# Graph attention: the closing normalisation moved into the loop over groups of edges

### Which function is being tuned?

```python
alpha = ex / (denom[dst] + SOFTMAX_EPS)
msg = xp[src] * alpha[:, :, None]
out = jax.ops.segment_sum(msg, dst, num_segments=N).reshape(N, HEADS * HEAD_DIM)
mu = out.mean(axis=-1, keepdims=True)
var = ((out - mu) ** 2).mean(axis=-1, keepdims=True)
out = (out - mu) * jax.lax.rsqrt(var + LN_EPS) * ln_w + ln_b
out = jax.nn.elu(out)
return out + x            # x1 in the kernel
...
x = _layernorm(x + _L1_gnn_ref(x, ...), axis=-1)   # so 2 * x1 + elu(...), normalised again
```

### What does the change do?

`attend_in_order` divides, normalises and stores each 128-row window itself, from the PSUM bank in which it was summed, and `end_attention` is called only in the other branch (not run with these inputs). The work of group g - 1 lies in iteration g, on VectorE in two blocks behind `logits(g+1)`, with `prepare(g+2)` between them; ScalarE takes the square roots, the ReLU and exponential of the ELU and the last scaling. The bank is now free when `pre` of its group is made (`pre_done`), not when it was copied. The two loads of edge data become one, x1 rows are loaded per group, and 128x256 results are stored to the output instead of 128x264 sums to the table.

```diff
+                def load_x(g, b, first):
+                    if not first:
+                        wait_alone(sp, pre_done, g - 1)
+                    at = start_of(g)
+                    sp.dma_start(x_rows[:, b % 2], x1[bass.ds(at, WINDOW), :]).then_inc(x_in[b % 2], 16)
...
-                                pe.wait_ge(copied, g - 1)
+                                pe.wait_ge(pre_done, g - 1)
...
+                def root(ready):
+                    act.wait_ge(var_done, ready)
+                    nc.scalar.activation(std[:], mean_var[:, :, 1], ACT.Sqrt, bias=c["ln_eps"][:]).then_inc(std_done, 1)
+                def powers(g, b):
+                    act.wait_ge(normed, g + 1)
+                    nc.scalar.activation(low[:], psum_a[b % 2][:, 0:FEAT], ACT.Relu, scale=-1.0, bias=below_one[:])\
+                        .then_inc(low_done, 1)
+                    act.wait_ge(low_done, g + 1)
+                    nc.scalar.activation(power[:], low[:], ACT.Exp, scale=-1.0).then_inc(power_done, 1)
+                def results(g, b, free):
+                    act.wait_ge(bias_done, g + 2)
                     if not free:
                         act.wait_ge(stored, 16 * (g - 1))
-                    nc.scalar.activation(agg_s[:, b % 2], psum_a[b % 2][:, 0:WIDE], ACT.Copy).then_inc(copied, 1)
+                    nc.scalar.activation(res[:, b % 2], pre[:, b % 2], ACT.Identity, scale=rstd[:, 1:2],
+                                         bias=bias[:]).then_inc(res_done, 1)
...
+                        if has(i, b, -1):
+                            root(2 * g - 1)
+                            if has(i, b, -2):
+                                results(g - 2, (b - 2) % TURN, not has(i, b, -4))
+                            powers(g - 1, (b - 1) % TURN)
...
+                def rows_of(b):
+                    return psum_a[b % 2][:, 0:FEAT]
+                def denominators(g, b):
+                    dve.wait_ge(copied, g + 1)
+                    nc.vector.tensor_scalar(inv[:, 0], psum_a[b % 2][:, FEAT:WIDE], SOFTMAX_EPS, None, ALU.add)\
+                        .then_inc(inv_part, 1)
+                def invert(g):
+                    dve.wait_ge(inv_part, g + 1)
+                    nc.vector.reciprocal(inv[:, 1], inv[:, 0]).then_inc(inv_done, 1)
+                def divide(g, b):
+                    dve.wait_ge(inv_done, g + 1)
+                    x = rows_of(b).rearrange("p (h d) -> p h d", h=HEADS)
+                    nc.vector.tensor_tensor(x, x, inv[:, 1].unsqueeze(2).to_broadcast([P, HEADS, HEAD_DIM]),
+                                            ALU.mult).then_inc(divided, 1)
+                def spreads(g, b, n):
+                    if n == 0:
+                        dve.wait_ge(divided, g + 1)
+                        nc.vector.bn_stats(stats[:, 0], rows_of(b)).then_inc(stat_done, 1)
+                    else:
+                        dve.wait_ge(pre_done, g + 1)
+                        nc.vector.bn_stats(stats[:, 1], pre[:, b % 2]).then_inc(stat_done, 1)
+                def moments(g, n):
+                    wait_alone(dve, stat_done, 2 * g + n + 1)
+                    nc.vector.bn_aggr(mean_var[:, n], stats[:, n]).then_inc(var_done, 1)
+                def invert_roots(g):
+                    dve.wait_ge(std_done, g + 1)
+                    nc.vector.reciprocal(rstd[:], std[:]).then_inc(rstd_done, 1)
+                def centre(g, b):
+                    nc.vector.scalar_tensor_tensor(out=rows_of(b), in0=rows_of(b), scalar=mean_var[:, 0, 0:1],
+                                                   in1=ln_w[:], op0=ALU.subtract, op1=ALU.mult).then_inc(centred, 1)
+                def shift_mean(g):
+                    dve.wait_ge(rstd_done, g + 1)
+                    nc.vector.scalar_tensor_tensor(out=bias[:], in0=mean_var[:, 1, 0:1], scalar=-1.0,
+                                                   in1=rstd[:, 1:2], op0=ALU.mult, op1=ALU.mult)\
+                        .then_inc(bias_done, 1)
+                def norm(g, b):
+                    dve.wait_ge(centred, g + 1)
+                    nc.vector.scalar_tensor_tensor(out=rows_of(b), in0=rows_of(b), scalar=rstd[:, 0:1], in1=ln_b[:],
+                                                   op0=ALU.mult, op1=ALU.add).then_inc(normed, 1)
+                def elu(g, b):
+                    dve.wait_ge(power_done, g + 1)
+                    nc.vector.scalar_tensor_tensor(out=rows_of(b), in0=rows_of(b), scalar=-1.0, in1=power[:],
+                                                   op0=ALU.max, op1=ALU.add).then_inc(elu_done, 1)
+                def add_x(g, b, times):
+                    dve.wait_ge(elu_done, g + 1)
+                    dve.wait_ge(x_in[b % 2], times)
+                    nc.vector.scalar_tensor_tensor(out=pre[:, b % 2], in0=x_rows[:, b % 2], scalar=2.0, in1=rows_of(b),
+                                                   op0=ALU.mult, op1=ALU.add).then_inc(pre_done, 1)
...
+                        prepare(1, 1, 0, True)
                     for b in range(TURN):
                         g = TURN * i + b
                         if not has(i, b, 0):
                             break
                         more = has(i, b, 1)
                         after, after_i = (b + 1) % TURN, i + (b + 1) // TURN
-                        if more:
-                            prepare(g + 1, after, after_i, not has(i, b, 1 - TURN))
+                        before, past = (b - 1) % TURN, has(i, b, -1)
                         weigh(g, b, 0)
                         if more:
                             find_ends(g + 1)
                         weigh(g, b, 1)
                         if more:
                             chain(g + 1, after, False)
-                        if has(i, b, -1):
+                        if past:
                             fall(g, b)
                         weigh(g, b, 2)
-                        if has(i, b, -1):
+                        if past:
                             scale_carry(g)
                         if more:
                             maxima(g + 1)
                         weigh(g, b, 3)
+                        if past:
+                            denominators(g - 1, before)
                         if more:
                             logits(g + 1, after, False)
+                        if past:
+                            invert(g - 1)
+                            divide(g - 1, before)
+                            spreads(g - 1, before, 0)
+                            moments(g - 1, 0)
+                        if has(i, b, 2):
+                            prepare(g + 2, (b + 2) % TURN, i + (b + 2) // TURN, not has(i, b, 2 - TURN))
+                        if past:
+                            invert_roots(g - 1)
+                            centre(g - 1, before)
+                            shift_mean(g - 1)
+                            norm(g - 1, before)
+                            elu(g - 1, before)
+                            add_x(g - 1, before, 16 * (2 * i + (b + 1) // 2))
+                            spreads(g - 1, before, 1)
+                            moments(g - 1, 1)
...
-        end_attention(nc, io, c, heads, x1, out)
+            end_attention(nc, io, c, heads, x1, out)
```

More of the change, by code:

```diff
@@ L1758, in attend_edges, with attend_in_order @@
         rounds(nc, c, one_round)
-def attend_in_order(nc, io, c, xpa, att, sums):
+def attend_in_order(nc, io, c, xpa, att, x1, out_dram):
     LINE = TILES + 2
@@ L1770, in attend_in_order @@
     with Phase(nc, "ord") as ph:
-        ids = ph.sb("ids", [P, TURN, 2 * TILES], I32)
-        near = ph.sb("near", [P, TURN, 2, TILES], I32)
+        meta = ph.sb("meta", [P, TURN, 4 * TILES], I32)
+        ids = meta[:, :, 0:2 * TILES]
+        near = meta[:, :, 2 * TILES:].rearrange("p b (d k) -> p b d k", d=2)
         ai = ph.sb("ai", [WINDOW, TURN, HEADS])
@@ L1803, in attend_in_order @@
         carry = ph.sb("carry", [1, WIDE])
+        ln_row = ph.sb("ln_row", [1, 2 * FEAT])
+        ln_w = ph.sb("ln_w", [P, FEAT])
+        ln_b = ph.sb("ln_b", [P, FEAT])
+        below_one = ph.sb("below_one", [P, 1])
+        x_rows = ph.sb("x_rows", [P, 2, FEAT])
+        inv = ph.sb("inv", [P, 2, HEADS])
+        stats = ph.sb("stats", [P, 2, 6])
+        mean_var = ph.sb("mean_var", [P, 2, 2])
+        std = ph.sb("std", [P, 2])
+        rstd = ph.sb("rstd", [P, 2])
+        pre = ph.sb("pre", [P, 2, FEAT])
+        bias = ph.sb("bias", [P, 1])
+        low = ph.sb("low", [P, FEAT])
+        power = ph.sb("power", [P, FEAT])
+        res = ph.sb("res", [P, 2, FEAT])
         psum_s = ph.ps("s", [WINDOW, 4, P])
@@ L1825, in attend_in_order @@
         copied, stored = ph.sem("agg_copied"), ph.sem("stored")
+        ln_in, ln_spread, ln_made = ph.sem("ln_in"), ph.sem("ln_spread"), ph.sem("ln_made")
+        x_in = [ph.sem(f"x_in{n}") for n in range(2)]
+        inv_part, inv_done, divided = ph.sem("inv_part"), ph.sem("inv_done"), ph.sem("divided")
```

(97 more changed lines are left out.)

3 lines of the change are left out of this document (2 added, 1 removed).

### What did one profiled run look like?

The page is one execution under the profiler, slowest core; times in us unless marked ns, Lnnn a source line. Parts: engine busy times, 40 slices in busy tenths (PEclk is TensorE's granted clock), DMA queues, the critical chain, the costliest instruction groups (busy, mean ns, idle before and its releaser), DMA issues. The chain is left out here.

```text
span 7577.7 us, 117357 instructions
## 1 busy us (share of the span) xinstructions
PE 5311.4 (70%) x34290; PEld 3145.8 (42%) x34290; DVE 3487.1 (46%) x9665; ACT 1102.9 (15%) x2679; POOL 3313.3 (44%) x3460
## 2 busy tenths in 40 slices
PE   4777777777777777777769768877888777777500
PEld 3222222222322222222238646665666555666300
DVE  5444444444444444444433345555555545555565
ACT  2000000000000000000014311111111111111233
POOL 1444444444444444444422255555555555555211
PEclk7777777777777777777779867777777777777755
DMA  4222222222222222222236433333333333333222
GB/s 167 74 74 74 73 74 74 74 73 72 74 73 74 73 74 72 76 74 74 73 115 233 158 90 90 92 87 88 91 90 88 90 85 89 91 87 89 68 88 83
DMA packets 380348, 673.78 MB, mean 89 GB/s; under 512 B 140095, under 2 KB 245101, under 8 KB 380255
## 3 DMA queue, kind: packets, MB, share of 16 engines
q0 software_dynamic: 167872, 476.15, 22.4%
q1 hardware_dynamic: 212383, 196.60, 8.8%
HBM read 557.39 MB, written 115.06 MB: 89 GB/s over the span
## 5 line engine op out<-in xcount | busy, mean ns | idle before, releaser
L848 POOL DMA_INDIRECT sub_xg<-y_rows,sub_meta x1668 | 1576.6, 945 | 2156.1 <-DVE sub_mids L1024 1682.5
L896 PE MATMUL sub_a<-sub_mids,sub_sel 128*32 128x128 f32 (+1 forms) x13344 | 1598.7, 355 | 883.9 <-issue 871.1
L1921 POOL DMA_INDIRECT ord_xg<-xpa_rows,ord_ids x1666 | 1576.1, 946 | 1174.0 <-PE ord_a L1988 592.9
L1019 DVE TENSOR_TENSOR sub_mids<-sub_w,sub_xg 128x256 f32<-128x256 f32 x834 | 354.0, 424 | 2171.5 <-remote 1117.0
L896 PEld LDWEIGHTS sub_a<-sub_mids,sub_sel 128*32 128x32 f32 x13344 | 538.2, 120 | 1763.1 <-issue 1634.5
L1988 PE MATMUL ord_a<-ord_xg,ord_sel 128*128 128x264 f32 x3332 | 1173.3, 502 | 36.8 <-issue 20.2
L1988 PEld LDWEIGHTS ord_a<-ord_xg,ord_sel 128*128 128x128 f32 x3332 | 780.9, 252 | 204.0 <-issue 36.1
L878 PE MATMUL sub_w<-sub_fc,sub_ht 64*128 64x256 f32 x3336 | 773.9, 494 | 123.6 <-issue 120.3
L1024 DVE TENSOR_TENSOR sub_mids<-sub_w,sub_xg 128x384 f32<-128x384 f32 x1668 | 844.3, 548 | 0.0
L1938 PE MATMUL ord_s<-ident,ord_sel 128*128 128x128 f32 x1666 | 346.2, 337 | 589.1 <-ACT ord_sel_t L2048 338.7
L960 ACT ACTIVATE sub_agg_s<-sub_a 128x256 f32<-128x256 f32 x556 | 213.1, 383 | 3430.5 <-remote 2170.8
(11 more groups left out here) (184 smaller groups left out, 4162.3 us busy)
## 6 DMA issues: line engine op xcount, KB each, us to landing
sub_sum_rows<-sub_agg_s SPq DMA_DIRECT2D x139, 256.0 KB
sub_xg<-y_rows,sub_meta POOLq DMA_INDIRECT x1668
ord_xg<-xpa_rows,ord_ids POOLq DMA_INDIRECT x1666
head_rows<-ord_agg_s SPq DMA_DIRECT2D x119, 132.0 KB
xpa_rows<-mid_proj SPq DMA_DIRECT2D x14, 924.0 KB
end_rows<-head_rows SPq DMA_DIRECT2D x14, 924.0 KB, 6.2
lin_xt<-in_x_t_dram SPq DMA_DIRECT2D x14, 896.0 KB, 7.4
y_rows<-lin_yb SPq DMA_DIRECT2D x14, 896.0 KB, 4.4
```

The source lines that it names most:

```text
L848: nc.gpsimd.indirect_dma_start(xg[:, b, k], None, y, bass.IndirectOffsetOnAxis(ids[:, b, 0, k:k + 1], 0))\
L896: mm = nc.tensor.matmul(a[ROWS * m:ROWS * (m + 1), 0:w].rearrange("p (q f) -> p q f", f=MUL), sel[:, b, k, m], of, start=(j == 0), stop=False,
L1019: nc.vector.tensor_tensor(mids[:, d:d + 2, 0::7], w[:, :, 0:2], xg[:, b, 2 * u:2 * u + 2, 0:MUL].unsqueeze(2).to_broadcast([P, 2, 2, MUL]) ...
L1921: nc.gpsimd.indirect_dma_start(xg[:, b, k], None, xpa, bass.IndirectOffsetOnAxis(ids[:, b, k:k + 1], 0))\
```

### What were the times without the change?

| what | value |
|---|---|
| median time | 7573.91 us |
| profiled execution, its time / its span | 7579.26 us / 7577.7 us |
| busy, whole span: PE, DVE, ACT, POOL | 5311.4, 3487.1, 1102.9, 3313.3 us |
| loop, 4380 to 7120 us: PE, DVE, ACT, POOL busy | 2157.17, 1406.98, 411.94, 1534.39 us |
| end phase, 7150 to 7577.7 us: PE, DVE, ACT, POOL busy | 0.00, 258.40, 163.04, 66.02 us |
| granted TensorE clock (mean), loop | 0.77 |
| VectorE idle before its copy of the turned ends (L2144), whole loop | 802.5 us, in 119 groups |
| ScalarE idle in the loop before its copies of turned matrices (L2048), put down to "remote" | 583.1 us, in 111 waits |

### Did it help?

Change in run time: +0.39%.

| | before | after |
|---|---|---|
| median of 23 runs | 7573.92 us | 7599.66 us |
| ratio of after to before, 95% interval | | 1.0039 [1.0027, 1.0051] |
| profiled execution, span | 7577.7 us | 7615.8 us |
| start of the first weighed quarter, group 0 / group 118 | 4407.5 / 7108.5 us | 4412.5 / 7575.9 us |
| loop between these two, per group (of 118) | 2701.0 us, 22.89 us | 3163.4 us, 26.81 us |

The change moved the time by 0.4%, where 7850 us were forecast. The two spans differ by 38.1 us, and the table splits that: 429.3 us saved behind the loop, 462.4 us more in the loop, 5.1 us more ahead of it.

What follows compares the result with a forecast made beforehand. The loop was taken as a ring through the engines, VectorE no bottleneck by its share, with little slack behind the logits. 7574 - 420 (end phase) + 680 (loop) gave 7834 us; forecast 7850 us, 8 in 10 between 7600 and 8120.

Steps and rivals of the forecast that it cites:

- Removed: End phase, 428 us with TensorE idle, goes; about 10 us return as the last group's drain, so some 420 us saved.
- Added: Between logits and first weighed quarter, each of 119 groups: near 3.9 us VectorE operations plus about 2.2 us ScalarE wait, 6.1 us.
- The slack: Between last logit operation and first weighed quarter: `prepare` and TensorE's sums end together, so TensorE's tail covers perhaps 0.4 us.
- the ring: One group's cycle through the engines: logits, exponentials, matrices, first weighed quarter, sums, scans; about 23.3 us a group.
- the sum of 7834 us: Whole kernel: 7574 us, less 420 for the end phase, plus 680 for the loop at 5.7 us a group.
- The other side: Half of VectorE's and ScalarE's waits for turned ends and matrices pass behind the longer tail: 3.1 us a group, 7525 us; faster 0.22.
- The clock: TensorE's clock, already at 0.77, may fall with longer pauses in the loop, making the time somewhat more than 7834 us.

### Why was the prediction wrong, and where it was right?

The main cause of the outcome: the work moved into the loop lengthened the stretch between the last logit operation and the next first weighed quarter (the first of a group's four `weigh` operations) by 6.5 us in each group, but 2.6 us of that were paid by waits elsewhere in the group; so a group grew by 3.9 us, 462 us in all, and that used up the 429 us that the end phase had cost. That the loop has such slack is shown by added VectorE time alone. The kernel before with 3.3 us of useless VectorE operations in each group, put where the moved work went, behind the logits and ahead of the first weighed quarter, took 1.0039 times as long [1.0013, 1.0064], 0.2 us a group, and its loop was 2700.4 us, against 2701.0 without them. With 6.5 us of them it took 1.0548 times as long, and the loop grew by 3.2 us a group, 3.3 us less than was put in. None of the moved work has to be there for it. The changed kernel got back 0.7 us less a group than that one; where they went is open.

**Removed, right.** Some 420 us were forecast to be saved, the end phase less the drain of the last group; measured are 429.3 us (469.2 us behind the start of the last group's first weighed quarter before, 39.9 after).

**Added, right.** Forecast were 3.9 us of VectorE operations and 2.2 us of waiting for ScalarE, 6.1 us; the stretch grew by 6.5 us in the mean of 100 groups. VectorE's wait for the exponential was 2.37 us in the mean, with a table load of 1.28 us in it. With ScalarE's square root replaced by an identity, both loads of a group vanished, the stretch shrank by 1.3 us and the loop by 0.9 us a group: ratio to before 0.9915. The Trainium skill, "ScalarE: Activation LUTs", section "What ACT_TABLE_LOAD costs", puts 1283 ns on the load and about 1380 ns more on a drain; the load agrees with the trace (1.28 us), the drain does not show here: the scaled ReLU ends at 5022.65 us, the load starts at 5022.67, and the exponential starts at 5023.97, 1.32 us after the ReLU's end.

**The slack, wrong: this is the step that failed.** The prediction said that TensorE's leftover sums and VectorE's `prepare` end together, so that there is little slack at that place, 0.4 us. It looked for slack only in what overlapped the stretch itself. The slack was in the rest of the group. Before, 20.06 us passed from the first weighed quarter to the last logit operation; with 3 us or more added behind the logits it was 16.6 to 17.7 us, and 17.25 us in the changed kernel. The signs stood in the profile of before: VectorE idle 802.5 us in the loop before its copy of the ends that TensorE had turned, ScalarE 583.1 us before its copies of turned matrices, the latter put down to "remote", a release by nothing that the profile records at that moment. Over 4 us a group of these waits began where TensorE's records have the result as finished; they are not time that the ring's own recorded operations need, and a delay put into the ring may be paid by them. The term that was mis-sized is the slack, 0.4 us forecast and 2.6 measured; with the added 6.5 us for 6.1 a group grew by 3.9 us instead of 5.7. That is 1.8 us in 118 groups, or 210 us of the 234 between the sum of 7834 us and the 7600 measured.

**The other side, half right.** The prediction's strongest way to a faster kernel was that half of those waits passes behind the longer stretch, so that a group grows by only 3.1 us and the time is 7525 us. That was the mechanism, with 2.6 us given back instead of 3.0. A faster kernel was given a chance of 0.22, and what came, a time within 0.5% of before, 0.08: that the 462 us added nearly equal the 429 us saved is a coincidence of two sizes.

**The clock, wrong in its effect.** The prediction saw more time if TensorE's clock fell with the longer pauses. It fell, from 0.77 to 0.67. The Trainium skill, "TensorE: Matmul & The Clock Gate", Part 1 on the HAM clock gate, says that idle stretches of the engine bring its clock down to half. The trace agrees: behind the pause of TensorE in the changed kernel the second quarter was turned at the half clock (1.2 GHz) in 88 of 100 groups, and with six matmuls added in that pause in 9 of 100. That the fall cost time does not show: with the added matmuls the clock was 0.77 again, and the time was 1.0057 times that of before [1.0031, 1.0083], not less than 1.0039. That run adds work together with clock, so it does not price the clock alone.

What stays open is what bounds the kernel before at 22.9 us a group. It is not VectorE's work (3.3 us more cost 0.2). It is not the number of columns TensorE works off behind the logits: with four of fourteen sums cut to 16 columns the loop was 2703.3 us, though TensorE at its lower clock was busy longer by the records, not shorter. Added matmuls that last 4.2 us a group in the records cost 0.8 us. In each of these kernels results of TensorE are taken up 2 to 5 us a group after the records have the matmul finished, somewhere between the first weighed quarter and the logits; the place moves with the edit, from the second turned quarter of the matrices to the ends or the chains, the two trips of the running maxima through TensorE. The semaphore increments in the traces say more than the records' modelled ends. When a wait ends late, the increment itself is late, with those of other matmuls that the records also have as long finished, and they come in bunches: in 45 of the 60 groups of before in which the second quarter was late by over 1 us, increments of two sums stood within 0.3 us of it, in 44 of them 42 or 43 ns apart, where the records of two sums never end less than 444 ns apart. Sums that the array made late, one after another, would be further apart. So this speaks for releases that were held back together; what holds them, no run here tells.

### What carries over to other kernels?

In a loop that is a ring through several engines, slack is not only what overlaps the stretch that you lengthen: add up the waits all along the ring, and take them as a rough bound on what a delay can be paid with. A few useless operations on the engine that will get the work, in two lengths, measure that slack before any work is moved; here 3.3 us cost 0.2 us and the next 3.2 us went one to one. The real work got back 0.7 us less than they did, so leave a margin. Then move no more than fits, and take table changes out of the moved work first: the two loads of 1.28 us a group, one of them on VectorE's chain, were the difference between 1.004 and 0.992.

### What did the runs show of the hardware that was not expected?

- Consumers of TensorE's results started long after the records of the matmuls end, and in the kernel before nearly only where the full clock was granted. Over 98 groups of the kernel before, the copy of the second turned quarter started 4.0 us after the recorded end in 63 groups with the full clock (2.4 GHz) at that moment, and 0.5 us after in 35 with the half clock (1.2 GHz); for the turned ends 3.3 us in 43 and 0.04 us in 55. The full clock alone does not make a release late: in the changed kernel all 100 turned ends were at the full clock and were copied 0.04 us after the recorded end, while all 100 spread chains, later in the same head and also at the full clock, were copied 2.7 us after it. A clock raised from 0.67 to 0.77 by added matmuls moved the records of the chains 1.8 us ahead and their consumer not at all.
- The late releases came in bunches. Between 4500 and 7000 us of the kernel before, 195 increments of the sums' semaphore came within 60 ns of the one ahead; by the records no two sums end less than 444 ns apart.
- TensorE's granted clock fell from 0.77 to 0.67 when four sums of a group were narrowed, and the time hardly moved (ratio 0.9974): less work and a lower clock came together.
